# A graph attention layer: the turned one-hot matrix is compared on VectorE instead of transposed on TensorE

## The chip, the core and the metric

The kernel runs on one core of a Trainium2 chip. The metric is device time in microseconds (us) of one execution, the median of several. Engines are named as in the profile: PE is TensorE (matmuls; PEld its weight loads), DVE is VectorE, ACT is ScalarE, POOL is GpSimd, SP is SyncE, and SPq and POOLq are the instruction streams from which those two issue transfers. PSUM is the accumulator memory that TensorE writes, SBUF the on-chip working memory.

## The reference

There are 6250 nodes and 100000 edges, sorted by destination `dst`. The layer normalizes the nodes, projects them, and for each edge forms two attention scores per head, one from the source node and one from the edge's own features. Both are turned into weights by a softmax over the edges that share a destination, and the weighted sums of source rows and of projected edge rows are added to the node.

```python
h_src = (X @ W_src.T).reshape(n, H, D); h_dst = (X @ W_dst.T).reshape(n, H, D)
e_src = einsum('nhd,hd->nh', h_src, attn_src); e_dst = einsum('nhd,hd->nh', h_dst, attn_dst)
a  = edge_softmax(leaky_relu(e_src[src] + e_dst[dst]), dst, n)
h_neigh = segment_sum(a[:, :, None] * h_src[src], dst, num_segments=n)
h_edge = (X_edge @ W_edge.T).reshape(-1, H, D); e_edge = einsum('ehd,hd->eh', h_edge, attn_edge)
a2 = edge_softmax(leaky_relu(e_edge + e_dst[dst]), dst, n)
h_edge_agg = segment_sum(a2[:, :, None] * h_edge, dst, num_segments=n)
return x + h_dst + h_neigh + h_edge_agg        # X = relu(layernorm(x)), H = 4, D = 32
```

## The kernel before

**Node phase.** 49 tiles of 128 nodes, in 7 groups, are normalized (DVE), transposed and projected (PE), and copied out of PSUM (ACT). SP stores for each group the rows that will be gathered (`table`, L316), the destination scores (`edst`, L318), and two copies of the node rows (`base`, L309, and `out`, L311). The same SP queue has before that loaded the inputs, the marks, and the first three chunks of edges (L272 to L275).

**Edge phase.** The edges are cut into 49 chunks of 2048 edges, each of 16 tiles of 128 edges, in two halves of 8 tiles. Because `dst` is sorted, the edges of a half point into a window of 128 consecutive nodes, whose first node is in `hm_i[:, 0, :]`. Buffers rotate over three chunks (`BUFS = 3`). For each chunk:

- POOL issues 16 indirect transfers (L446), each of which gathers 128 rows of `table` by `src`. Before each it waits for the transfer eight before it (`LAG = 8`), and before a chunk for the buffer of three chunks earlier. No other instruction runs on POOL in this phase.
- SP loads the edge features `xe` (1 MB), the indices and the destination runs two chunks ahead, and `window` (the `edst` rows of the two windows), loads `base_rows` and stores the finished windows.
- DVE builds the one-hot matrix `hot` two chunks ahead (L841): edges on the partitions, nodes of the window along the row, by comparing a row of node numbers in PSUM with each edge's place in the window. It serves PE as the weights of the sums (L575).
- PE needs for the destination scores the same matrix turned: nodes on the partitions, edges along the row. `turn(c, i, q, m)` transposes four tiles of `hot` into PSUM (L516) and ACT's `turned_copy` (L684) copies them to `turned` in bf16, four times per chunk. `project` multiplies `xe` with the edge weights (L529) and `turned` with `window` (L530), in six packs, which ACT copies to `he` (L691). PE and ACT do this for chunk c + 1 at the end of their step for chunk c.
- `softmax(d)` on DVE begins with waits for all 16 gathers of its chunk and for `he` (first instruction L901). It scans the maxima of the runs, prepares the marks of the next chunk (`run_marks`: `same`, L848, and `keep`, L851), and forms the messages (L962 to L966) that PE sums in the next step. At its end, the second half of `hot` two chunks ahead is built.

The order on each engine is written by hand; engines meet only at semaphores. `steps_ps`, the row of node numbers that L841 reads, lies in PSUM; `same` and `keep`, which L851 reads and writes, lie in SBUF. After the last gather the last chunk's softmax and sums remain, and the last two windows are stored.

Of the kernel before, what the change touches and what calls it, by code (L numbers as in the profile page):

```python
# [25 lines left out]
I32 = mybir.dt.int32  # L26
# [4 lines left out]
P = 128  # L31
# [17 lines left out]
LAG = 8  # L49


def gnn_program(nc, x, src_t, dst_t, dst_runs, half_marks, tile_marks, dst_line, edge, w_src, w_dst, w_edge,
                a_src, a_dst, a_edge, out, nodes):
    node_tiles = x.shape[0] // P
    groups = node_tiles // NGRP
# [16 lines left out]
    with ctx:  # L72
        def sb(name, shape, dt=F32):
            return ctx.enter_context(nc.sbuf_tensor(name, shape, dt))
# [4 lines left out]
        def sem(name):  # L79
# [43 lines left out]
        hot_memory = sb("hot_memory", [P, max(BUFS * TILES * P, node_tiles * NROW)])  # L123
        hot = hot_memory[:, 0:BUFS * TILES * P].rearrange("p (q t f) -> p q t f", q=BUFS, t=TILES)
        rows_out = hot_memory[:, 0:node_tiles * NROW].rearrange("p (t f) -> p t f", f=NROW)
        turned = sb("turned", [P, TILES, P], BF16)
        he = sb("he", [P, BUFS, TILES, HROW])

# [78 lines left out]
            node_bn node_mv var_ready std_ready inv_ready normed_ready n_turned ht_ready n_proj node_rows  # L207
            split split_ready base_added table_out edst_out base_out fill_out
            marks_ready line_step unfit_ready order_turned order_known
            hot_ready turned_ready turned_out proj_ready he_ready same_ready keep_ready chain  # L210
            z_ready zt_ready ends_ready across_in across_ready start_ready shifted_ready drop_ready
            weights_ready rescale_ready diag_ready factors_ready wt_ready msg_ready
            agg_done agg_out carried final_link half_result result_ready windows_out
# [44 lines left out]
        def _(sp):  # L258
# [12 lines left out]
            def load(c, i, q):  # L271
# [3 lines left out]
                sp.dma_start(runs[:, q, :, :], dst_runs[bass.ds(c, 1), :, :].rearrange("a p (k e) -> (a p) k e", k=3)  # L275
                             ).then_inc(runs_in[q], 16)

            def load_windows(c, i, q):
                for s in range(2):
                    first = sp.value_load(hm_i[0:1, 0, bass.ds(2 * c + s, 1)], min_val=0, max_val=nodes)  # L280
                    sp.dma_start(window[:, q, s, :], edst[bass.ds(first, P), :]).then_inc(window_in[2 * q + s], 16)
# [11 lines left out]
            def load_base(c, i, q):  # L293
                for s in range(2):
                    first = sp.value_load(hm_i[0:1, 0, bass.ds(2 * c + s, 1)], min_val=0, max_val=nodes)
                    sp.dma_start(base_rows[:, q, s, :], base[bass.ds(first, P), :]).then_inc(base_in[q], 16)

            for c in range(BUFS):
                load(c, 0, c)

# [45 lines left out]

            def step(c, i, q):

                if isinstance(c, int) and c == 0:
                    return  # L350
                after = ahead(c, i, q, 2)
                if after:
                    hold(S["z_ready"], c)
                    hold(S["proj_ready"], c * len(packs))
                    load(*after)
                    load_windows(*after)
                hold(S["result_ready"], c - 2)
# [118 lines left out]
        def _(pe):  # L476
# [31 lines left out]
            node_project(node_tiles - 1, (node_tiles - 1) % 2)  # L508


            def turn(c, i, q, m):

                wait(pe, S["turned_out"], c * quads + m - 1)
                pe.wait_ge(S["hot_ready"], 2 * c + m // (quads // 2) + 1)
                for j in range(4):
                    last = pe.transpose(turn_ps[m % 2][:, j * P:(j + 1) * P], hot[:, q, 4 * m + j, :], ident[:, :])  # L516
                last.then_inc(S["turned_ready"], 1)

            def project(c, i, q, n):

                pe.wait_ge(S["turned_out"], c * quads + packs[n][-1] // 4 + 1)
                wait(pe, S["he_ready"], c * len(packs) + n - 1)
                if n == 0:
                    pe.wait_ge(x_in[q], 16 * (i + 1))
                    for s in range(2):
                        pe.wait_ge(window_in[2 * q + s], 16 * (i + 1))
                for j, t in enumerate(packs[n]):
                    o = j * HROW
                    pe.matmul(proj_ps[n % 2][:, o:o + ROW], xe[:, q, t, :], w_edge_t[:, :], start=True, stop=True)  # L529
                    last = pe.matmul(proj_ps[n % 2][:, o + ROW:o + HROW], turned[:, t, :],  # L530
                                     window[:, q, t // HALF, :], start=True, stop=True)
                last.then_inc(S["proj_ready"], 1)

            def front_rest(c, i, q):

                for n in range(len(packs)):
                    project(c, i, q, n)
                    if n + 2 < quads:
                        turn(c, i, q, n + 2)

            def turn_logits(d):
                pe.wait_ge(S["z_ready"], d + 1)
# [24 lines left out]
            def aggregate(d, q, s, t0, t1):  # L567


                u = 2 * d + s  # L570
                if t0 == 0:
                    pe.wait_ge(S["msg_ready"], u + 1)
                    wait(pe, S["agg_out"], u - 1)
                for t in range(s * HALF + t0, s * HALF + t1):
                    pe.matmul(agg_ps[s][:, 0:G * GC], hot[:, q, t, :], msg[:, t, :, :].rearrange("p g k -> p (g k)"),  # L575
                              start=(t == s * HALF), stop=False)
                if t1 < HALF:
                    return
                pe.wait_ge(S["carried"], d + 1)
                if s == 0:  # L580
                    carry = carry_in[:, :, :].rearrange("p g k -> p (g k)")
                else:
                    pe.wait_ge(S["agg_out"], u)
                    carry = agg_sb[:, 0, :]
                pe.matmul(agg_ps[s][:, 0:G * GC], carry_hot[:, s, :], carry, start=False, stop=True  # L585
                          ).then_inc(S["agg_done"], 1)

            def step(c, i, q):

                def sums_of(s, t0, t1):  # L590
                    if not (isinstance(c, int) and c == 0):
                        aggregate(c - 1, (q - 1) % BUFS, s, t0, t1)

                after = ahead(c, i, q, 1)
                sums_of(0, 0, 4)
                turn_logits(c)
                sums_of(0, 4, 6)
                gather_ends(c)
                sums_of(0, 6, HALF)
                if after:  # L600
                    turn(*after, 0)
                spread_starts(c)
                if after:
                    turn(*after, 1)
# [8 lines left out]
            turn(0, 0, 0, 0)  # L613
            turn(0, 0, 0, 1)
            front_rest(0, 0, 0)
            over(pe, chunks, BUFS, step)
            for s in range(2):
# [24 lines left out]
        def _(act):  # L642
# [35 lines left out]
            over(act, groups, 2, node_group)  # L678
            node_row(node_tiles - 1, (node_tiles - 1) % 2, (groups - 1) % 2, NGRP - 1)

            def turned_copy(c, i, q, m):
                act.wait_ge(S["turned_ready"], c * quads + m + 1)
                wait(act, S["proj_ready"], c * len(packs))
                act.activation(turned[:, 4 * m:4 * m + 4, :], turn_ps[m % 2][:, :].rearrange("p (a f) -> p a f", a=4),  # L684
                               ACT.Copy).then_inc(S["turned_out"], 1)

            def he_copy(c, i, q, n):
                if n == 0:
                    wait(act, S["msg_ready"], 2 * (c - BUFS + 1))
# [5 lines left out]
            def front_rest(c, i, q):  # L695
                for n in range(len(packs)):
                    he_copy(c, i, q, n)
                    if n + 2 < quads:
                        turned_copy(c, i, q, n + 2)

            def exps(d):
                act.wait_ge(S["drop_ready"], d + 1)
# [11 lines left out]

            def step(c, i, q):
                after = ahead(c, i, q, 1)
                if after:
                    turned_copy(*after, 0)
                    turned_copy(*after, 1)
                exps(c)  # L720
                for s in range(2):
                    if not (isinstance(c, int) and c == 0):
# [2 lines left out]
                    front_rest(*after)  # L725

            act.wait_ge(S["base_added"], groups)
            turned_copy(0, 0, 0, 0)
            turned_copy(0, 0, 0, 1)
            front_rest(0, 0, 0)  # L730
            over(act, chunks, BUFS, step)
            for s in range(2):
# [13 lines left out]
        def _(v):  # L746
# [41 lines left out]
            def node_group(g, i, q):  # L788
# [12 lines left out]
                if not (isinstance(g, int) and g == groups - 1):  # L801
# [15 lines left out]
            v.wait_ge(S["marks_ready"], 4)  # L817
# [3 lines left out]
            v.wait_ge(S["marks_ready"], 6)  # L821
# [17 lines left out]
            def one_hot(c, i, q, s):  # L839
                wait(v, S["agg_done"], 2 * (c - BUFS) + s + 1)  # L840
                v.tensor_tensor(hot[:, q, s * HALF:(s + 1) * HALF, :], bc(steps_ps, 1, HALF),  # L841
                                bc(rel[:, bass.ds((2 * c + s) * HALF, HALF)], 2, P), ALU.is_equal
                                ).then_inc(S["hot_ready"], 1)

            def run_marks(c, i, q):

# [39 lines left out]
            def softmax(d, i, q):  # L886
# [8 lines left out]
                    v.wait_ge(S["chain"], d * links + done[0])  # L895


                for t in range(TILES):
                    v.wait_ge(gather_sem[t], 16 * (d + 1))
                v.wait_ge(S["he_ready"], (d + 1) * len(packs))  # L900
# [84 lines left out]

            v.wait_ge(S["table_out"], 16 * groups)
            v.wait_ge(S["split_ready"], groups)
            for c in range(2):
                for s in range(2):
                    one_hot(c, 0, c, s)  # L990
# [135 lines left out]
```

## Time and profile before

| | us |
|---|---|
| median of 3 runs | 1087.06 (1083.92 to 1087.87) |
| the profiled execution | 1083.98 |
| its span in the trace | 1082.2 |
| PE, DVE, POOL, ACT busy | 918.2, 772.0, 766.9, 344.4 |

The profile is of one execution. Its page has the busy time of each engine, the chain of work that ended last, and the costliest groups of instructions by line. The trace behind it is asked for a line, a tile, the instructions of a stretch in order of time, or busy times by stretches. A gather's row on POOL ends before its data has landed: POOL is on it for 0.94 us, and it lands 2.5 us after the issue in the median.

### The profile page before, as it was taken

What the parts mean: (1) busy time and instruction counts of PE and PEld (TensorE: products, weight loads), DVE (VectorE), ACT (ScalarE), POOL (GpSimd) and SP (SyncE); (2) the same over time, 40 slices, a digit from 0 to 9 for tenths busy, and PEclk for the clock granted to TensorE, in tenths of its full rate; (3) what the DMA queues carried; (4) which work ended last, traced back from release to release, by engine and by line L of the source; (5) the groups of instructions that cost most, each with busy time, mean ns of one, the idle gap of its engine ahead of it and who ended that gap; (6) DMA issues with size and microseconds to landing.
All of it is one profiled execution on the core that took longest, in us unless ns stands there. A gap on an engine that the chain in (4) does not pass through costs nothing.

```text
span 1082.2 us, 22466 instructions
## 1 busy us (share of the span) xinstructions
PE 918.2 (85%) x5450; PEld 750.7 (69%) x5450; DVE 772.0 (71%) x1958; ACT 344.4 (32%) x847; POOL 766.9 (71%) x834
## 2 busy tenths in 40 slices
PE   6744898899898998988898898988888988988986
PEld 4434677677677776777786776777776767867764
DVE  6834577677777776786786776777867866867755
ACT  5712233233233233332332332332332322323320
POOL 2557777777777777777777777777777777777760
PEclk9966999999999899998999999999999998999998
DMA  9994345445445454454454454454444544544420
GB/s 290 219 186 114 105 118 161 113 119 157 111 131 145 111 142 134 114 158 116 116 160 112 116 161 110 119 158 111 136 140 111 148 129 113 154 121 115 117 58 15
DMA packets 119196, 142.42 MB, mean 132 GB/s; under 512 B 46336, under 2 KB 98944, under 8 KB 112896
## 3 DMA queue, kind: packets, MB, share of 16 engines
q1 hardware_dynamic: 93648, 89.07, 27.7%
q0 software_dynamic: 25088, 53.04, 20.8%
q8 instruction: 10, 0.16, 0.1%
q14 instruction: 18, 0.15, 0.0%
q10 hardware_dynamic: 432, 0.00, 0.0%
HBM read 125.59 MB, written 16.44 MB: 131 GB/s over the span
## 4 chain that ended last, share of the span: by engine, by line
issue 47%; DMA 21%; POOL 18%; SPq 5%; PE 4%; DVE 3%; POOLq 1%; DVEq 0%; ACT 0%
DMA rows<-table,idx 20%; POOL rows L446 18%; PE agg_ps L575 2%; SPq L318 1%; SPq L311 1%; SPq L316 1%; DVE msg L966 1%; DMA table<-hot_memory 1%; SPq L283 1%; SPq L309 1%; PE turn_ps L516 0%; PE agg_ps L585 0%; POOLq L445 0%; DVE scan_ps L901 0%; DVE wt_ps L912 0%
## 5 line engine op out<-in xcount | busy, mean ns | idle before, releaser
L446 POOL DMA_INDIRECT rows<-table,idx x784 | 741.2, 945 | 248.6 <-issue 207.3
L575 PE MATMUL agg_ps<-msg,hot_memory 128*128 128x264 f32 x1568 | 428.3, 414 | 0.3 <-DVE msg L966 0.3
L575 PEld LDWEIGHTS agg_ps<-msg,hot_memory 128*128 128x128 f32 x1568 | 299.8, 204 | 45.1 <-DVE msg L966 0.8
L529 PE MATMUL proj_ps<-w_edge_t,xe 128*128 128x132 f32 x1568 | 276.2, 313 | 0.9 <-DMA window<-edst 0.9
L529 PEld LDWEIGHTS proj_ps<-w_edge_t,xe 128*128 128x128 f32 x1568 | 244.2, 194 | 14.2 <-ACT turned L684 1.2
L684 ACT ACTIVATE turned<-turn_ps 128x512 bf16<-128x512 f32 x196 | 117.0, 597 | 422.6 <-PE turn_ps L516 419.2
L691 ACT ACTIVATE he<-proj_ps 128x432 f32<-128x432 f32 (+1 forms) x294 | 138.8, 489 | 109.6 <-PE proj_ps L530 108.2
L901 DVE TENSOR_REDUCE scan_ps<-he 128x64 f32<-128x192 f32 x49 | 18.6, 380 | 175.5 <-DMA rows<-table,idx 175.5
L516 PE MATMUL turn_ps<-ident,hot_memory 128*128 128x128 f32 x784 | 131.3, 293 | 12.2 <-DVE hot_memory L841 12.2
L530 PE MATMUL proj_ps<-window,turned 128*128 128x12 bf16 x784 | 134.8, 172 | 0.0
L841 DVE TENSOR_TENSOR hot_memory<-wt_ps,rel 128x1024 f32<-128x1024 f32 x98 | 119.0, 1217 | 10.6 <-DMA table<-hot_memory 10.6
L966 DVE TENSOR_TENSOR msg<-he,wt_ps 128x1024 f32<-128x1024 f32 x98 | 119.0, 1214 | 0.0
L963 DVE TENSOR_TENSOR msg<-rows,wt_ps 128x1024 f32<-128x1024 f32 x98 | 118.6, 1210 | 0.0
L516 PEld LDWEIGHTS turn_ps<-ident,hot_memory 128*128 128x128 f32 x784 | 93.2, 149 | 24.4 <-DVE hot_memory L841 12.5
L543 PE MATMUL scan_ps<-ident,z 128*128 128x128 f32 x49 | 17.3, 352 | 100.2 <-DVE z L906 100.1
L543 PEld LDWEIGHTS scan_ps<-ident,z 128*128 128x128 f32 x49 | 7.1, 146 | 120.3 <-DVE z L906 120.3
L713 ACT ACTIVATE agg_sb<-agg_ps 128x264 f32<-128x264 f32 x98 | 37.4, 382 | 136.2 <-PE agg_ps L585 131.3
L530 PEld LDWEIGHTS proj_ps<-window,turned 128*128 128x128 bf16 x784 | 77.4, 99 | 0.0
L585 PE MATMUL agg_ps<-carry_in,carry_hot 128*128 128x264 f32 x98 | 37.4, 471 | 0.0
L912 DVE TENSOR_TENSOR_SCAN wt_ps<-keep,scan_ps 128x128 f32<-128x128 f32 x49 | 21.0, 428 | 21.8 <-PE scan_ps L543 21.8
L549 PEld LDWEIGHTS scan_ps<-ends,group_sel 128*8 128x8 f32 x98 | 4.8, 89 | 42.9 <-DVE ends L915 42.9
L504 PE MATMUL proj_ps<-w_node,ht 128*128 128x264 f32 x98 | 34.2, 440 | 0.4 <-ACT ht L664 0.2
(107 smaller groups left out, 768.8 us busy)
## 6 DMA issues: line engine op xcount, KB each, us to landing
xe<-edge SPq DMA_DIRECT2D x49, 1024.0 KB
rows<-table,idx POOLq DMA_INDIRECT x784, 2.5
runs<-dst_runs SPq DMA_DIRECT2D x49, 192.0 KB
base_rows<-base SPq DMA_DIRECT2D x98, 64.0 KB
out<-result SPq DMA_DIRECT2D x98, 64.0 KB
table<-hot_memory SPq DMA_DIRECT2D x7, 462.0 KB, 8.4
base<-xn SPq DMA_DIRECT2D x7, 448.0 KB, 6.5
out<-xn SPq DMA_DIRECT2D x7, 448.0 KB, 6.5
```

Source lines behind the costliest of these rows:

```text
L446: g_.indirect_dma_start(out=rows[:, q, t, :], out_offset=None, in_=table[:, :], in_offset=bass.IndirectOffsetOnAxis(ap=idx[:, q, t:t + 1], ...
L516: last = pe.transpose(turn_ps[m % 2][:, j * P:(j + 1) * P], hot[:, q, 4 * m + j, :], ident[:, :])
L529: pe.matmul(proj_ps[n % 2][:, o:o + ROW], xe[:, q, t, :], w_edge_t[:, :], start=True, stop=True)
L530: last = pe.matmul(proj_ps[n % 2][:, o + ROW:o + HROW], turned[:, t, :], window[:, q, t // HALF, :], start=True, stop=True)
L575: pe.matmul(agg_ps[s][:, 0:G * GC], hot[:, q, t, :], msg[:, t, :, :].rearrange("p g k -> p (g k)"), start=(t == s * HALF), stop=False)
L585: pe.matmul(agg_ps[s][:, 0:G * GC], carry_hot[:, s, :], carry, start=False, stop=True).then_inc(S["agg_done"], 1)
L684: act.activation(turned[:, 4 * m:4 * m + 4, :], turn_ps[m % 2][:, :].rearrange("p (a f) -> p a f", a=4), ACT.Copy).then_inc(S["turned_out" ...
L691: act.activation(he[:, q, packs[n][0]:packs[n][-1] + 1, :], proj_ps[n % 2][:, 0:len(packs[n]) * HROW].rearrange("p (a f) -> p a f", f=HROW ...
L713: act.activation(agg_sb[:, s, :], agg_ps[s][:, 0:G * GC], ACT.Copy).then_inc(S["agg_out"], 1)
L841: v.tensor_tensor(hot[:, q, s * HALF:(s + 1) * HALF, :], bc(steps_ps, 1, HALF), bc(rel[:, bass.ds((2 * c + s) * HALF, HALF)], 2, P), ALU.i ...
L963: v.tensor_tensor(msg[:, a:b, 0:HEADS, 0:DH], rows[:, q, a:b, 0:P].rearrange("p t (h k) -> p t h k", k=DH), w[:, :, 0:HEADS, :].to_broadca ...
L966: v.tensor_tensor(msg[:, a:b, HEADS:G, 0:DH], he[:, q, a:b, 0:P].rearrange("p t (h k) -> p t h k", k=DH), w[:, :, HEADS:G, :].to_broadcast ...
```

## The change

The turned matrix is no longer made from `hot`. The destinations of a chunk, 2048 integers, are loaded by one transfer to all 128 partitions (`load_row`, 128 times the same 8 KB), and DVE compares them with `node_id`, a column with the node that each partition stands for, one instruction per half chunk (`turned_hot`: 1024 integers in, 1024 bf16 values out, one number per partition as the other operand). PE's transpositions and ACT's copies of one-hots go. `turned` and `dst_row` have one buffer each: `turned_hot(d + 1)` stands at the head of `softmax(d)`, ahead of the waits for the gathers, and waits for the row and for PE to have projected chunk d; `load_row(c + 1)` stands at the head of SP's step for chunk c and waits for both compares of chunk c. The first row is loaded ahead of the first three chunks of edges, and `turned_hot(0)` runs once `table` has been stored.

```diff
+        dst_row = sb("dst_row", [P, CHUNK], I32)
+        node_id = sb("node_id", [P, halves])
+            def load_row(c):
+                sp.dma_start(dst_row[:, :], dst_rows[bass.ds(c, 1), :].to_broadcast([P, CHUNK])
+                             ).then_inc(S["row_in"], 16)
+            load_row(0)
             for c in range(BUFS):
                 load(c, 0, c)
             def step(c, i, q):                                    # SP
+                if ahead(c, i, q, 1):
+                    hold(S["turned_ready"], 2 * c + 2)
+                    load_row(c + 1)
...
-            def turn(c, i, q, m):                                 # PE
-                wait(pe, S["turned_out"], c * quads + m - 1)
-                pe.wait_ge(S["hot_ready"], 2 * c + m // (quads // 2) + 1)
-                for j in range(4):
-                    last = pe.transpose(turn_ps[m % 2][:, j * P:(j + 1) * P], hot[:, q, 4 * m + j, :], ident[:, :])
-                last.then_inc(S["turned_ready"], 1)
             def project(c, i, q, n):
-                pe.wait_ge(S["turned_out"], c * quads + packs[n][-1] // 4 + 1)
+                pe.wait_ge(S["turned_ready"], 2 * c + packs[n][-1] // HALF + 1)
...
-            def turned_copy(c, i, q, m):                          # ACT
-                act.wait_ge(S["turned_ready"], c * quads + m + 1)
-                wait(act, S["proj_ready"], c * len(packs))
-                act.activation(turned[:, 4 * m:4 * m + 4, :], turn_ps[m % 2][:, :].rearrange("p (a f) -> p a f", a=4),
-                               ACT.Copy).then_inc(S["turned_out"], 1)
...
+            v.tensor_scalar(node_id[:, :], hm_i[:, 0, :], iota_col[:, 0:1], None, ALU.add).then_inc(S["marks_ready"], 1)
+            def turned_hot(c):                                    # DVE
+                v.wait_ge(S["row_in"], 16 * (c + 1))
+                wait(v, S["proj_ready"], c * len(packs))
+                for s in range(2):
+                    ins = v.tensor_scalar(turned[:, s * HALF:(s + 1) * HALF, :].rearrange("p t e -> p (t e)"),
+                                          dst_row[:, s * HALF * P:(s + 1) * HALF * P],
+                                          node_id[:, bass.ds(2 * c + s, 1)], None, ALU.is_equal)
+                    ins.then_inc(S["turned_ready"], 1)
...
+                if ahead(d, i, q, 1):                             # DVE, head of softmax(d)
+                    turned_hot(d + 1)
                 for t in range(TILES):
                     v.wait_ge(gather_sem[t], 16 * (d + 1))
```

## Rows read from the trace of the kernel before

**Rows 1.** The page: the chain that ended last, by engine; costliest groups by line.

```profile
issue 47%; DMA 21%; POOL 18%; SPq 5%; PE 4%; DVE 3%; POOLq 1%; DVEq 0%; ACT 0%
...
L446 POOL DMA_INDIRECT rows<-table,idx x784 | 741.2, 945 | 248.6 <-issue 207.3
...
L684 ACT ACTIVATE turned<-turn_ps 128x512 bf16<-128x512 f32 x196 | 117.0, 597 | 422.6 <-PE turn_ps L516 419.2
...
L516 PE MATMUL turn_ps<-ident,hot_memory 128*128 128x128 f32 x784 | 131.3, 293 | 12.2 <-DVE hot_memory L841 12.2
```

**Rows 2.** Timeline (start, length in us): POOL's first gathers, two of one chunk, the last.

```profile
69.88 1.13 POOL L446 DMA_INDIRECT rows<-table,idx  x1 [9.95 <-DMA table<-hot_memory]
...
517.53 0.94 POOL L446 DMA_INDIRECT rows<-table,idx  x1 [0.30 <-issue]
...
539.99 0.94 POOL L446 DMA_INDIRECT rows<-table,idx  x1 [0.30 <-issue]
...
1048.87 0.94 POOL L446 DMA_INDIRECT rows<-table,idx  x1 [0.30 <-issue]
```

**Rows 3.** Waits of DVE between 100 and 1040 us: total, times, longest.

```profile
DVE scan_ps L901 <- DMA rows<-table,idx: 150.8, 47, 4.1
```

**Rows 4.** Timeline of DVE and PE, 526 to 537 us.

```profile
526.44 1.22 DVE L841 TENSOR_TENSOR hot_memory<-wt_ps,rel 128x1024 f32<-128x1024 f32 x1
...
527.78 0.47 PE L529 MATMUL proj_ps<-w_edge_t,xe 128*128 128x132 f32 x2
...
531.47 0.38 DVE L901 TENSOR_REDUCE scan_ps<-he 128x64 f32<-128x192 f32 x1 [3.81 <-DMA rows<-table,idx]
...
536.55 0.42 DVE L882 TENSOR_TENSOR result<-other,wt_ps 128x256 f32<-128x256 f32 x1
```

**Rows 5.** Timeline of DVE, 49 to 55 us.

```profile
52.15 1.01 DVE L819 TENSOR_SCALAR tile_keep<-tile_keep 8x1568 f32<-8x1568 f32 x1
```

**Rows 6.** Timeline of POOL, 45 to 55 us.

```profile
45.25 2.08 POOL L428 TENSOR_TENSOR xn<-xn,he 128x896 f32<-128x896 f32 x1
...
52.40 0.83 POOL L420 CAST edst_parts<-edst_rest 128x28 bf16<-128x28 f32 x1
...
54.34 0.21 POOL L420 CAST edst_parts<-edst_rest 128x28 bf16<-128x28 f32 x1
```

**Rows 7.** Timeline of DVE: the node rows' normalization with POOL idle, and beside L428.

```profile
8.56 1.88 DVE L795 TENSOR_SCALAR normal<-xn,moments,spread 128x128 f32<-128x128 f32 x7
...
45.80 3.15 DVE L795 TENSOR_SCALAR normal<-xn,moments,spread 128x128 f32<-128x128 f32 x7
```

**Rows 8.** Timeline of DVE: `keep` in three chunks.

```profile
220.41 0.29 DVE L851 TENSOR_SCALAR keep<-same 128x256 f32<-128x256 f32 x1
...
260.76 0.50 DVE L851 TENSOR_SCALAR keep<-same 128x256 f32<-128x256 f32 x1
...
321.31 0.29 DVE L851 TENSOR_SCALAR keep<-same 128x256 f32<-128x256 f32 x1
```

**Rows 9.** Timeline of POOL beside these three.

```profile
220.03 1.17 POOL L446 DMA_INDIRECT rows<-table,idx  x1 [0.30 <-issue]
...
260.20 0.95 POOL L446 DMA_INDIRECT rows<-table,idx  x1 [0.30 <-issue]
...
321.38 1.04 POOL L446 DMA_INDIRECT rows<-table,idx  x1 [0.30 <-issue]
```

**Rows 10.** Stretches: us, then busy (and count) of PE, PEld, DVE, ACT, POOL; PEclk, DMA share, GB/s.

```profile
24.00:28.00 4.00, 4.00 (x19) 2.45 (x17) 2.92 (x13) 3.56 (x19) 3.12 (x6) 1.00 1.01 355
...
60.00:64.00 4.00, 0.00 (x0) 0.00 (x0) 0.00 (x0) 0.00 (x0) 0.00 (x0) 0.50 1.20 220
...
510.00:515.00 5.00, 4.41 (x23) 3.17 (x24) 2.78 (x12) 0.71 (x2) 3.77 (x4) 1.00 0.24 54
```

**Rows 11.** Timeline of SP's queue: a load of `xe`; a step's last stores.

```profile
502.33 0.35 SPq L273 DMA_DIRECT2D xe<-edge  x1
...
537.96 2.16 SPq L345 DMA_DIRECT2D out<-result  x2
```

More of the change, by code:

```diff
@@ L49, with gnn_program @@
 LAG = 8
-def gnn_program(nc, x, src_t, dst_t, dst_runs, half_marks, tile_marks, dst_line, edge, w_src, w_dst, w_edge,
+def gnn_program(nc, x, src_t, dst_t, dst_runs, half_marks, tile_marks, dst_line, dst_rows, edge, w_src, w_dst, w_edge,
                 a_src, a_dst, a_edge, out, nodes):
@@ L209, in gnn_program @@
             marks_ready line_step unfit_ready order_turned order_known
-            hot_ready turned_ready turned_out proj_ready he_ready same_ready keep_ready chain
+            hot_ready row_in turned_ready proj_ready he_ready same_ready keep_ready chain
             z_ready zt_ready ends_ready across_in across_ready start_ready shifted_ready drop_ready
@@ L537, in front_rest @@
                     project(c, i, q, n)
-                    if n + 2 < quads:
-                        turn(c, i, q, n + 2)
             def turn_logits(d):
@@ L571, in aggregate @@
                 if t0 == 0:
+                    pe.wait_ge(S["hot_ready"], u + 1)
                     pe.wait_ge(S["msg_ready"], u + 1)
@@ L599, in step @@
                 sums_of(0, 6, HALF)
-                if after:
-                    turn(*after, 0)
                 spread_starts(c)
-                if after:
-                    turn(*after, 1)
                 sums_of(1, 0, HALF // 2)
@@ L612, in _ @@
             pe.matmul(wt_ps[0:1, 0:P], unfit[:, :], ident[:, :], start=True, stop=True).then_inc(S["order_turned"], 1)
-            turn(0, 0, 0, 0)
-            turn(0, 0, 0, 1)
             front_rest(0, 0, 0)
@@ L697, in front_rest @@
                     he_copy(c, i, q, n)
-                    if n + 2 < quads:
-                        turned_copy(c, i, q, n + 2)
             def exps(d):
@@ L716, in step @@
                 after = ahead(c, i, q, 1)
-                if after:
-                    turned_copy(*after, 0)
-                    turned_copy(*after, 1)
                 exps(c)
@@ L727, in _ @@
             act.wait_ge(S["base_added"], groups)
-            turned_copy(0, 0, 0, 0)
-            turned_copy(0, 0, 0, 1)
             front_rest(0, 0, 0)
@@ L816, in _ @@
             v.tensor_tensor(goes_on[:, :], hm_i[:, 1, :], hm_i[:, 0, :], ALU.is_equal).then_inc(S["marks_ready"], 1)
-            v.wait_ge(S["marks_ready"], 4)
+            v.tensor_scalar(node_id[:, :], hm_i[:, 0, :], iota_col[:, 0:1], None, ALU.add).then_inc(S["marks_ready"], 1)
+            v.wait_ge(S["marks_ready"], 5)
             v.tensor_tensor(carry_sel[:, :], carry_sel[:, :], goes_on[:, :], ALU.mult).then_inc(S["marks_ready"], 1)
@@ L820, in _ @@
                             ).then_inc(S["marks_ready"], 1)
-            v.wait_ge(S["marks_ready"], 6)
+            v.wait_ge(S["marks_ready"], 7)
             v.tensor_tensor(line_steps, line[:, 1:tiles + 1], line[:, 0:tiles], ALU.subtract).then_inc(S["line_step"], 1)
@@ L987, in _ @@
             v.wait_ge(S["split_ready"], groups)
+            turned_hot(0)
             for c in range(2):
@@ L1115 @@
         "dst_runs": runs.reshape(chunks, P, 3 * P), "half_marks": np.ascontiguousarray(half_marks),
-        "tile_marks": np.ascontiguousarray(tile_marks), "dst_line": dst_line, "edge": edge,
+        "tile_marks": np.ascontiguousarray(tile_marks), "dst_line": dst_line,
+        "dst_rows": np.ascontiguousarray(here.reshape(chunks, CHUNK)), "edge": edge,
         "w_src": a["L0_gnn_W_src"], "w_dst": a["L0_gnn_W_dst"], "w_edge": a["L0_gnn_W_edge"],
```

## The prediction

> **What bounds the kernel now.** I read the page first: the chain that ended last, then the costliest groups. The chain is "issue" 47%, DMA 21% and POOL 18% [rows 1]; "issue" is time without a visible cause, so I looked at the line behind it, the gather. POOL shows 784 of them at 945 ns [rows 1]. The timeline shows how they follow each other: 0.94 us of work, 0.30 us of idle "issue", again and again; from 517.53 to 539.99 there are 18 steps, so one per 1.248 us [rows 2]. From the first gather at 69.88 to the last at 1048.87 there are 783 steps in 978.99 us, 1.250 each [rows 2]. So nearly 979 us of the 1082 are one engine's fixed beat, 16 beats or 20.0 us a chunk. The rest is the stretch up to the first gather, 70 us, and some 33 us of tail.
>
> The waits of DVE say the same from the other side: it waits before L901 for the gathers in every chunk, 150.8 us in 47 times, 3.2 us each [rows 3]. DVE, PE and ACT have room; POOL has none. The groups that the change takes away, 131 us of PE and 117 us of ACT [rows 1], stand beside this beat, so their removal is worth nothing: PE's and ACT's queues only get more idle time. What is worth something is any edit that touches POOL's beat, the way to the first gather, or the tail.
>
> **The change part by part.**
>
> *Removed: 784 transpositions, 196 copies.* 0 us, hidden by the beat. The tail has none of them (they are done for the chunk ahead), so it stays as it is. PE's extra wait for `hot` is met long before, since `hot` is built two chunks ahead.
>
> *Added on DVE: 98 compares of 1024 elements.* Place first. `turned_hot(d + 1)` follows L841, which ends at 527.66, and the gathers let L901 start at 531.47 [rows 4]. PE's projection of chunk d, for which it also waits, is in its last pair of matmuls at 527.78 to 528.25 [rows 4], and loses transpositions ahead of them. So it falls into DVE's 3.2 us gap [rows 3]. Its length: the trace has no compare with these operands. From below and above: L819 is a tensor_scalar from SBUF to SBUF over 1568 elements in 1.01 us [rows 5], L851 the same kind over 256 in 0.29 us [rows 8], which makes 0.55 ns per element and for 1024 elements 0.29 + 768 x 0.00055 = 0.71 us; L841 reads PSUM and takes 1.22 us for 1024 [rows 4]. I take 0.71, since the new instruction has both ends in SBUF and one tensor operand like L819 and L851. The pair is then 1.4 us (at most 2.4) in a gap of 3.2: 0 us on DVE itself. Without that cover a chunk would lose the 1.4 us, but it would need the gap to shrink by more than half.
>
> *What the compares do to POOL.* This is where I see the price. DVE instructions at the rate of 0.55 ns per element and POOL instructions exclude each other. A CAST on POOL of 0.21 us took 0.83 beside L819: it started at 52.40, L819 ended at 53.16, the CAST at 53.23 [rows 5, 6]. With a per-partition operand it is no different: L795, which has two, takes 1.88 us for seven when POOL is idle and 3.15 when it starts inside POOL's L428 [rows 6, 7]. And a gather is touched in the same way, though not through its whole length. Three meetings of `keep` with a gather give its map [rows 8, 9]. Started 0.38 us into a gather, `keep` ran at once to 0.67 and the gather took 1.17 instead of 0.94: 0.23 longer, so POOL wanted the port at 0.67 - 0.23 = 0.44. Started at 0.56, `keep` itself took 0.50 instead of 0.29: it got the port at 0.77. Started 0.07 before a gather, it ended 0.22 into it and the gather took 0.10 longer: a first short need at 0.12. So on the beat of 1.25 us there are two places where POOL wants the port, a point at 0.12 and a stretch from 0.44 to 0.77, and all that is held past their beginning is added to the beat; since the beat has no slack, it is added to the kernel.
>
> A compare holds the port 0.71 us and two follow each other. By where the first starts: (a) from 0.12 to 0.44 (26% of the beat), it ends on average at 0.99, 0.55 late; POOL takes its 0.33 us stretch, the second compare goes at once after it and ends at 0.77 + 0.71 = 1.48, 0.11 past the next point at 1.37; sum 0.66. (b) 0.44 to 0.77 (26%): DVE waits to 0.77, 0.11 late at the next point, then the second compare covers 0.71 of which POOL could have used the first 0.32 for the way to its stretch: 0.39; sum 0.50. (c) 0.77 to 1.37 (48%): on average 1.07 + 0.71 - 1.37 = 0.41, and again 0.39; sum 0.80. The mean is 0.17 + 0.13 + 0.38 = 0.69 us per pair. DVE's chain starts with the landing of a gather, whose distance from the beat varies, so I take even shares. 48 pairs lie inside the gathers' time: 33 us.
>
> Bounds. Above: if POOL gets nothing between the two compares, the port is held 1.42 us; the same three cases give 1.26, 0.82 and 1.12, mean 1.08, 52 us. Below: the same reckoning for the 49 `keep` of 0.29 us gives 2 x 0.145 x 0.29/1.25 = 0.067 each, 3.3 us in all, while the trace shows 978.99 - 783 x 1.2478 = 2.0 us of excess over the beat, 60% of it [rows 2]. By that measure the 33 are 20.
>
> The Trainium skill (SBUF — State Buffer, section "Who interferes with whom") has the rule behind this: a VectorE instruction in a two-port mode and GpSimd have one port pair under an exclusive lock for the whole instruction, and descriptors for GpSimd's transfers are among what is blocked; the page measured release at VectorE's end plus about 115 ns. The rows agree on the lock; on the release the CAST, which ended 0.07 us after L819, shows no such addition. With the page's 115 ns at roughly two blocks a pair, an estimate from its figure, the sum would be 11 us higher.
>
> *Added on SP: 49 loads of 1 MB, `load_row`.* In the loop they are not on the path. SP's step ends at 540.12 and issues `load_row` for two chunks on there, whose compare stands 20 us after 527.7, at 547.6 [rows 4, 11]. An equal amount, `xe`, issued at 502.33, is through before the rate falls back to 54 GB/s at 510 [rows 10, 11]: 5 to 7 us. So the row is in at 546 to 548, about when it is wanted, and DVE's gap covers 2 us more. A gather has 8 beats, 10 us, to land before POOL waits for it. Loads of `idx` and `xe` behind the row are for a chunk two on. 0 us, between 0 and what the rival below gives.
>
> *At the start* the load is on the path. From 60 to 64 us no engine works and the transfers are at a share of 1.20 [rows 10]: the first gather waits for `table` [rows 2] and `table` for everything in front of it on the same queue, to which one more MB comes. While the like `xe` loads run, 355 GB/s are moved, at the end 220 [rows 10]: 1.05 MB are 3.0 or 4.8 us. Below, 0 if a gap in the queue takes it. I take 3.5, nearer to the loads' own rate. `node_id` and `turned_hot(0)` come before DVE has anything due: 0.
>
> *Sum*, against the profiled execution: 1083.98 + 33 + 3.5 = 1120.5 us. That execution lies 3 us under the median of the three runs (1087.06), so a median would come out between 1120 and 1124; I say 1121.
>
> **The rivals.**
>
> *The compare runs at one element a cycle (not slower).* Integers in and bf16 out may keep DVE from the fast rate; then it takes L841's 1.22 us, uses one port, and POOL is not touched. For it: no row has this pair of types. Against: the fast rows differ from the slow ones only in operands and places. 2.4 us still fit into 3.2. Only the start remains: 1083.98 + 3.5 = 1087.5, no measurable change. It decides from one thing, whether the compare is seen at 1.2 us or 0.7.
>
> The Trainium skill (VectorE: DVE Perf Modes, "What auto-detection actually checks") makes two elements a cycle depend, for one tensor operand, on both ends in SBUF and even sizes, not on the type. By this the rival falls; no row of this trace has integers in such an instruction.
>
> *POOL gets nothing between the compares:* 52 us instead of 33, 1139.5. For it: the compares follow without a wait. Against: nothing in the trace shows two such in a row beside a waiting POOL.
>
> *The row load becomes the bound.* 128 partitions read the same 8 KB. The loop is: result at 537.0, stores to 540.1, issue 0.5, transfer t, compares 1.4, then 5.5 from L901 to the result: 10.5 + t, against a chunk of 20.0 + 0.7. It decides from t = 10 us, less than 105 GB/s. At t = 12 a chunk is 22.5 us, 1084 + 3.5 + 48 x 2.5 = 1207. Against: at 5 to 7 us for `xe` there is a factor of nearly two.
>
> **Chances.** Forecast (fast compares, POOL gets in between, 0.4 to 0.9 us a pair): 66%. POOL shut out: 14%. One element a cycle: 13%. Row load the bound: 4%. What I can't name: 3%, two of them faster and one slower. The range runs from 1084 + 0 + 20 = 1104 to 1087 + 4 + 52 = 1143 and leaves out the third, fourth and last. What a measurement of this kernel can tell from no change is 0.5%, 5.4 us. Slower by more: 85%; within: 13%; faster: 2%.
>
> **What would show it.** The compare at 0.7 us, some at 1.0 where they wait; gathers of 1.2 to 1.6 us once or twice a chunk at the time of the compares and 0.94 elsewhere; a beat of 1.29 on the mean; first gather at 73 instead of 70; DVE's wait for the gathers no shorter than 1.5 us; PE and ACT with 130 and 117 us less work. The forecast is wrong if the compares show 1.2 us, or if the gathers' lengths don't change beside compares of 0.7.

## The result and the profile after

The changed kernel takes 1098.07 us (median of 4 runs, 1097.57 to 1100.67), the kernel before 1085.49 in the same comparison (4 runs, 1083.17 to 1087.87): a ratio of 1.0121, interval 1.0090 to 1.0151. It is 13 us slower. 1121 was forecast, 1104 to 1143 as the range: the sign and the place were right, the size was nearly three times too large.

The page of the changed kernel: its chain by engine, then groups (line, engine, operation, shapes, count; busy us, mean ns; idle before and its releaser).

```profile
DMA 39%; issue 36%; POOL 18%; DVE 3%; PE 2%; POOLq 1%; ACT 0%; SPq 0%; DVEq 0%
...
L456 POOL DMA_INDIRECT rows<-table,idx x784 | 754.4, 962 | 250.6 <-issue 196.6
...
L833 DVE TENSOR_SCALAR turned<-dst_row,node_id 128x1024 bf16<-128x1024 int32 x98 | 71.3, 768 | 32.0 <-DMA dst_row<-dst_rows 13.2
```

The chain is still the gathers, now at 962 ns in the mean instead of 945 [rows 1]. The compares take 0.77 us: the fast rate, as taken. The groups of 131 us on PE and 117 us on ACT are gone and the time is longer, so they stood beside the beat.

The changed kernel's timeline, POOL (start, length, us): first and last gather.

```profile
71.98 1.53 POOL L456 DMA_INDIRECT rows<-table,idx  x1 [11.98 <-DMA table<-hot_memory]
...
1064.08 0.94 POOL L456 DMA_INDIRECT rows<-table,idx  x1 [0.30 <-issue]
```

Against [rows 2] that divides the difference of the two profiled spans, 1096.0 - 1082.2 = 13.8 us: the first gather is 2.1 us later, the 783 steps take 992.10 instead of 978.99, 13.1 more, and the tail is 31.9 instead of 33.3, 1.4 less. Spread over the pairs of compares that is 13.1/48 = 0.27 us, where 0.69 was forecast. Not all of it is lost beside the pairs, as is shown below.

The same timeline, POOL and DVE, beside three pairs.

```profile
254.66 1.45 DVE L833 TENSOR_SCALAR turned<-dst_row,node_id 128x1024 bf16<-128x1024 int32 x2
255.24 1.01 POOL L456 DMA_INDIRECT rows<-table,idx  x1 [0.30 <-issue]
256.56 0.94 POOL L456 DMA_INDIRECT rows<-table,idx  x1 [0.30 <-DMA rows<-table,idx]
...
335.94 0.75 DVE L833 TENSOR_SCALAR turned<-dst_row,node_id 128x1024 bf16<-128x1024 int32 x1
336.10 1.40 POOL L456 DMA_INDIRECT rows<-table,idx  x1 [0.30 <-issue]
337.81 0.94 POOL L456 DMA_INDIRECT rows<-table,idx  x1 [0.30 <-issue]
...
399.61 1.21 POOL L456 DMA_INDIRECT rows<-table,idx  x1 [0.31 <-issue]
399.95 1.42 DVE L833 TENSOR_SCALAR turned<-dst_row,node_id 128x1024 bf16<-128x1024 int32 x2 [0.65 <-PE proj_ps L532]
401.12 1.06 POOL L456 DMA_INDIRECT rows<-table,idx  x1 [0.30 <-issue]
```

These are the cases (b), (c) and (a) of the prediction. A pair that starts at 0.66 of the beat, and waits a moment, costs the next gather 0.07 us and the one after nothing; it was priced at 0.50. A pair that starts 0.16 before a gather costs it 0.46; priced at 0.80. A pair that starts 0.34 into a gather costs it 0.27 and the next 0.12; priced at 0.66. Read anew, POOL has two needs in a beat. The first is not later than 0.12: what is held past it is lost (335.94 + 0.75 = 336.69, 0.59 into the gather, 0.47 past 0.12; lost 0.46). The second is asked for at 0.46 (a compare that started at 0.45 ran at once, one at 0.47 waited) but may be served as late as 0.81: the compare from 399.95 held the port to 400.70, 1.09 into the gather, and the loss was 0.27, not 1.09 - 0.44 = 0.65. There the gather ends 0.12 us after the compare. The ten pairs that start 0.09 to 0.45 into a gather fit this: the one at 359.17 starts 0.12 into the gather of 359.05, its first compare ends at 0.87, and the gather takes 1.00, 0.06 longer.

Where then did the map's stretch from 0.44 come from? From one meeting, `keep` at 220.41 [rows 8, 9]. The row of the kernel before that stands right ahead of it on DVE:

```profile
219.97 0.41 DVE L848 TENSOR_TENSOR same<-runs 128x256 f32<-128x256 int32 x1
```

`same` ran from before the gather of 220.03 until 0.35 into it, 0.23 past 0.12, and 0.23 is what that gather lost. A second meeting, at 639.83, has the same offsets and the same 1.17 us. `keep` always follows `same` at the same distance, so these meetings alone do not tell the two apart; but `keep` ended 0.67 into the gather, and by the compares a hold that ends before 0.81 costs nothing. So the loss goes to `same`, which reads two tensors from SBUF. By the Trainium skill (SBUF — State Buffer, "Who interferes with whom") a VectorE instruction with two SBUF inputs contends with a GpSimd instruction that reads SBUF; these two meetings agree, 0.23 us each.

The changed kernel has more of them. One, of POOL and DVE:

```profile
610.75 1.30 POOL L456 DMA_INDIRECT rows<-table,idx  x1 [0.30 <-issue]
610.83 0.40 DVE L841 TENSOR_TENSOR same<-runs 128x256 f32<-128x256 int32 x1
```

`same` ends 0.48 into the gather, 0.36 past 0.12, and the gather takes 0.36 longer. In the kernel before, `same` held 3 gathers past 0.12 and cost 0.5 us in all; in the changed one, whose pairs shift it in the beat, 15 gathers and 3.6 us, each the end of `same` less 0.12 to within 0.01 us. That divides the 13.1 us once more: 9.9 are lost in gathers beside the 48 pairs, 0.21 a pair; 0.4 in the first gather, which takes 1.53 instead of 1.13 beside `turned_hot(0)`; and about 3 are the further meetings of `same`. (These parts are sums over single gathers and fit the total to 0.4 us.)

DVE's waits for the gathers between 100 and 1040 us, of the changed kernel:

```profile
DVE scan_ps L896 <- DMA rows<-table,idx: 78.7, 37, 3.1
```

150.8 us before [rows 3], 1.5 us less per chunk: the pair went into the gap, as costed.

### The profile page after: what moved, and what is told of

Its sections match the earlier page's. It is cut to its first block, busy times and chain, and to the rows that moved or that the text cites. A ratio compares the mean times of both kernels' runs of the same rounds, so it can differ in the third digit from the quotient of the medians.

```text
span 1096.0 us, 20450 instructions
## 1 busy us (share of the span) xinstructions
PE 883.3 (81%) x4666; PEld 693.3 (63%) x4666; DVE 842.6 (77%) x2057; ACT 231.9 (21%) x651; POOL 780.2 (71%) x834
## 4 chain that ended last, share of the span: by engine, by line
DMA 39%; issue 36%; POOL 18%; DVE 3%; PE 2%; POOLq 1%; ACT 0%; SPq 0%; DVEq 0%
DMA rows<-table,idx 38%; POOL rows L456 17%; DVE normal L777 2%; PE proj_ps L514 1%; PE agg_ps L576 1%; DMA table<-hot_memory 1%; DMA xn<-x 0%; POOL xn L438 0%; PE turn_ps L505 0%; POOLq L455 0%; POOL edst_parts L430 0%; ACT he L671 0%; POOL edst_rest L434 0%; SPq L318 0%; DVE bn L745 0%
## 5 line engine op out<-in xcount | busy, mean ns | idle before, releaser
L456 POOL DMA_INDIRECT rows<-table,idx x784 | 754.4, 962 | 250.6 <-issue 196.6
L576 PE MATMUL agg_ps<-msg,hot_memory 128*128 128x264 f32 x1568 | 467.9, 443 | 0.4 <-issue 0.4
L576 PEld LDWEIGHTS agg_ps<-msg,hot_memory 128*128 128x128 f32 x1568 | 320.8, 218 | 56.4 <-issue 1.5
L531 PEld LDWEIGHTS proj_ps<-w_edge_t,xe 128*128 128x128 f32 x1568 | 248.7, 197 | 33.3 <-issue 17.9
L691 ACT ACTIVATE rescale<-drop 8x1 f32<-8x1 f32 x49 | 9.9, 202 | 529.3 <-DVE drop L938 529.3
L833 DVE TENSOR_SCALAR turned<-dst_row,node_id 128x1024 bf16<-128x1024 int32 x98 | 71.3, 768 | 32.0 <-DMA dst_row<-dst_rows 13.2
L957 DVE COPY msg<-wt_ps 128x64 f32<-128x64 f32 x98 | 26.3, 268 | 23.4 <-PE wt_ps L565 22.7
L561 PEld LDWEIGHTS scan_ps<-rescale_diag,ones 8*128 8x128 f32 x98 | 15.9, 201 | 40.4 <-DVE rescale_diag L945 34.4
L586 PE MATMUL agg_ps<-carry_in,carry_hot 128*128 128x264 f32 x98 | 39.9, 498 | 0.0
L561 PE MATMUL scan_ps<-rescale_diag,ones 8*128 8x8 f32 x98 | 20.4, 278 | 18.0 <-DVE rescale_diag L945 17.9
```

What stands on the lines that cost most here:

```text
L456: g_.indirect_dma_start(out=rows[:, q, t, :], out_offset=None, in_=table[:, :], in_offset=bass.IndirectOffsetOnAxis(ap=idx[:, q, t:t + 1], ...
L561: pe.matmul(scan_ps[:, P + 4 * TILES:P + 4 * TILES + G], ones8[:, :], rescale_diag[:, :], start=True, stop=True).then_inc(S["factors_ready ...
L833: ins = v.tensor_scalar(turned[:, s * HALF:(s + 1) * HALF, :].rearrange("p t e -> p (t e)"), dst_row[:, s * HALF * P:(s + 1) * HALF * P], ...
```

## The experiments

In the table, the beat's excess is what the 783 steps take beyond 783 x 1.2478 us, from the first and last gather of each profile; the gap is DVE's wait for gathers per chunk (total over 47 chunks).

| kernel | median, us | ratio to before | first gather | excess | gap |
|---|---|---|---|---|---|
| before | 1085.49 | 1 | 69.88 | 2.0 | 3.2 |
| changed | 1098.07 | 1.0121 (1.0090 to 1.0151) | 71.98 | 15.1 | 1.7 |
| node ids in PSUM | 1087.13 | 1.0017 (1.0004 to 1.0029) | 72.23 | 2.2 | 0.7 |
| before, with compares alone | 1097.13 | 1.0106 (1.0077 to 1.0134) | 71.17 | 13.9 | 1.1 |
| first row late | 1095.18 | 1.0102 (1.0074 to 1.0130) | 70.61 | 12.9 | 1.7 |
| 1024 and 16 | 1093.57 | 1.0077 (1.0061 to 1.0094) | 72.08 | 10.3 | 2.2 |
| one of 2048 | 1119.80 | 1.0317 (1.0296 to 1.0338) | 73.04 | 36.6 | 2.2 |
| four of 512 | 1103.10 | 1.0159 (1.0130 to 1.0189) | 73.05 | 20.1 | 1.6 |
| eight of 256 | 1088.57 | 1.0027 (1.0016 to 1.0038) | 72.19 | 5.5 | 0.7 |
| 384, 640, 384, 640 | 1105.38 | 1.0143 (1.0126 to 1.0160) | 76.62 | 17.1 | 1.6 |
| 640, 384, 640, 384 | 1095.30 | 1.0088 (1.0071 to 1.0105) | 72.61 | 10.3 | 1.4 |

The run with 384 first and the last three below ran on a chip on which the kernel before took 1090.06 us; only their ratios compare with the others.

**Node ids in PSUM.** One compare with the same work, without the fast rate.

```diff
-                    ins = v.tensor_scalar(turned[...], dst_row[...], node_id[:, bass.ds(2 * c + s, 1)], None, ALU.is_equal)
+                    v.tensor_tensor(turned[...], dst_row[...],
+                                    node_ps[:, bass.ds(2 * c + s, 1)].to_broadcast([P, HALF * P]), ALU.is_equal)
```

> The changed kernel with the node ids of the compare in PSUM, so that it is a tensor_tensor with one SBUF input (1.22 us like the one-hot compare) instead of a tensor_scalar. Row loads and everything else as in the changed kernel. Port theory (the compare's fast rate takes a port that the gathers need): the beat goes back from 1.267 to 1.250 us, gathers of over 1.0 us are gone, last gather some 13 us earlier, 1085 to 1087 in all, with DVE's wait for the gathers shorter by 1 us a chunk. Rival (the 49 MB of row loads slow the gathers): still 1097 to 1099.

Groups of its page:

```profile
L457 POOL DMA_INDIRECT rows<-table,idx x784 | 741.5, 946 | 250.8 <-issue 197.2
...
L833 DVE TENSOR_TENSOR turned<-dst_row,turn_ps 128x1024 bf16<-128x1024 int32 x98 | 115.3, 1218 | 15.4 <-DMA dst_row<-dst_rows 11.8
```

The compares are 0.45 us longer each, the gathers are back at 946 ns, and the kernel is 11 us faster than the changed one. All row loads are still there, so they cost the beat nothing. This is what was expected from the port.

**The compares alone in the kernel before.**

```diff
+        spare = sb("spare", [P, TILES, P], BF16)
+            def turned_hot(c):        # called at the head of softmax(c - 1)
+                for s in range(2):
+                    v.tensor_scalar(spare[half s], fixed[half s], iota_col[:, 0:1], None, ALU.is_equal)
```

> The kernel before with the compares added and nothing else: two a chunk at the head of softmax, of 1024 words that lie fixed in SBUF, into a tile that nobody reads. Transpositions, copies stay, no row loads. Port theory: 13 to 15 us more than before, all in the beat, first gather still at 70. Rival (row loads): no change, 1085.

11.9 us of excess more than before, with the compares as the only addition, and 12 us in the median, a little under the 13 to 15 expected. 8.2 of them are lost beside the pairs after the first and most of the rest at `same`, which here holds 15 gathers for 4.1 us. With the run above, compares that hold the port, and the `same` that they shift, are settled as the cause of the beat's part, and the loads as no part of it.

**The first row's place.**

```diff
-            load_row(0)
             for c in range(BUFS):
                 load(c, 0, c)
...
             over(sp, groups, 2, store_rows)
+            load_row(0)
```

> The changed kernel with the first row load behind the last table store instead of ahead of the first edge loads. If the first gather is late by the load's place in the queue: first gather at 70 instead of 72 and 2 us less, 1096. If that was scatter between executions: 1098.

The first gather is at 70.6. The seven profiles of comparable runs with the row at the front have it at 71.98 to 73.05, mean 72.5; the three without at 69.88, 71.17 and 70.61, mean 70.6. So the row's place costs some 1.9 us, as was expected; it rests on the one profile of this run and on the scatter of the others, since the intervals of the two ratios overlap.

**What the second compare is worth.** The second of each pair cut to 16 elements.

> The changed kernel with the second compare of each pair cut from 1024 to 16 elements (the turned matrix of second halves is left out, so that half of the scores is wrong). The map read after the result (POOL needs the port at 0.12 us into a gather, and from 0.46 for something that a compare can cover until 0.81) makes the second compare nearly free: 13 instead of 15 us by a reckoning over even starts, so 1 to 3 us less than the changed kernel, 1096. The map of the prediction (a stretch that must begin at 0.44) made the second compare worth more than half of the pair: then 6 to 8 us less, 1091.

4.8 us less excess, between the 1 to 3 of the new map and the 6 to 8 of the old one. It is not the price of the second compares, which single meetings give. Here is a pair whose second compare is cut, again 0.16 ahead of a gather:

```profile
396.06 0.90 DVE L835 TENSOR_SCALAR turned<-dst_row,node_id 128x1024 bf16<-128x1024 int32 x2
396.22 1.40 POOL L456 DMA_INDIRECT rows<-table,idx  x1 [0.30 <-DMA rows<-table,idx]
```

The gather takes 1.40 as beside the whole pair of 335.94: there the second compare costs nothing. It costs nothing in case (b) either, 0.08 a pair with and without it. In case (a) the gather behind the pair takes 0.94 instead of 1.05: 0.11 in each of ten pairs, 1.1 us in all, which is the new map's size. The rest of the 4.8 us is a matter of places: first compares that meet POOL elsewhere (13 pairs of case (c) lose 0.31 each instead of 0.41, those of case (a) 0.06 instead of 0.16 in the gather that they start in), 0.4 in the very first gather, and 1.1 less at `same`. So a difference of two totals mixes what an instruction costs with what it shifts.

**One compare instead of two.**

```diff
-                for s in range(2):
-                    ins = v.tensor_scalar(turned[half s], dst_row[half s], node_id[...], None, ALU.is_equal)
+                v.tensor_scalar(turned[:, :, :].rearrange("p t e -> p (t e)"), dst_row[:, :],
+                                node_id[:, bass.ds(2 * c, 1)], None, ALU.is_equal).then_inc(S["turned_ready"], 2)
```

> The changed kernel with one compare of 2048 elements per chunk instead of two of 1024 (both halves against the first half's node ids, so half of the scores is wrong). If the port is held for the whole instruction and given to POOL between two: the hold of 1.25 us costs 0.56 to 1.25 us wherever it starts, 38 us by the reckoning over even starts where two halves give 15: some 20 to 25 us more than the changed kernel, 1120. Rival (the port is given up inside an instruction, or its length doesn't matter): 1098 to 1102.

Its timeline, DVE and POOL:

```profile
464.86 1.28 DVE L832 TENSOR_SCALAR turned<-dst_row,node_id 128x2048 bf16<-128x2048 int32 x1
465.03 1.93 POOL L456 DMA_INDIRECT rows<-table,idx  x1 [0.30 <-issue]
```

The compare ends at 466.14, 1.11 into the gather; 1.11 - 0.12 = 0.99 us late, and the gather took 1.93 instead of 0.94. The port is held through the whole instruction, and the 1120 expected from that came. The same 2048 elements in two pieces cost 13 us, in one 34.6: between two pieces POOL gets its turn.

**Four of 512 and eight of 256.**

> The changed kernel with four compares of 512 elements per chunk (0.44 us each). By the same reckoning 10 us instead of 15, since each is held shorter past a need: 4 to 6 us less than the changed kernel, 1093. By the map of the prediction 24 instead of 33: 9 less, 1089. If only the total time of holding counts: same or 1 to 2 more.

> The changed kernel with eight compares of 256 elements per chunk (0.29 us each, 2.3 in all, about DVE's gap). The reckoning gives 13 us, 2 less than with two halves: the fixed part of each compare eats what the shorter hold gives back; 1094 to 1098. By the map of the prediction 34, 1 more than two halves: 1099.

Both missed. Four pieces cost 18 us, more than two; eight cost 3.5. The new map lacked something. In most chunks the four of 512 show one pattern: started or released at 0.70, they end at 1.19, 1.58, 0.73 and 1.12 of the beat, and the gather takes 1.25. Is it the number of pieces, or where they end?

**The same four sizes in two orders.**

```diff
-                        a, n = s * HALF * P + r * HALF * P // 2, HALF * P // 2
+                    for r, n in ((0, 384), (384, 640)):       # other run: ((0, 640), (640, 384))
```

> The changed kernel with four compares per chunk of 384, 640, 384 and 640 elements instead of 512 each. With 512 each, most chunks fell into one pattern: the third and fourth compare follow each other just before POOL asks again, and POOL waits for the fourth, 0.30 us. If that is a matter of the distance of 0.40 us between equal compares, other sizes break it and the cost lies between that of eight and of two compares, 5 to 13 us over the kernel before, 1090 to 1098. If four compares in a row cost more as such, 1101 to 1105 as with 512.

That didn't tell the two apart. The second and the fourth compare end where they did, since 384 + 640 = 2 x 512. The other order moves the ends of the first and the third:

> The changed kernel with compares of 640, 384, 640 and 384 elements: the same four sizes and the same 1.7 us as 384 first, in the other order. From the usual start at 0.70 the compares then end at about 1.26, 1.58, 0.80 and 1.12 on the beat instead of 1.13, 1.58, 0.66 and 1.12. If what counts is whether a compare ends while POOL asks (from the start of a gather, 1.25, to 0.12, and from 0.46 to 0.81), POOL gets in at 1.26 and at 0.80, and the 0.30 us of these chunks goes: 3 to 7 us over the kernel before. If four compares cost 17 us by their number or their total, 1.3 to 1.6% over it as with 384 first.

The timelines: the order with 384 first (DVE, POOL); then, as a fence of its own, the eight of 256.

```profile
584.69 1.69 DVE L835 TENSOR_SCALAR turned<-dst_row,node_id 128x384 bf16<-128x384 int32 x4
585.26 1.24 POOL L456 DMA_INDIRECT rows<-table,idx  x1 [0.30 <-issue]
```

```profile
535.83 2.45 DVE L835 TENSOR_SCALAR turned<-dst_row,node_id 128x256 bf16<-128x256 int32 x8
...
536.44 0.95 POOL L456 DMA_INDIRECT rows<-table,idx  x1 [0.31 <-issue]
537.69 0.95 POOL L456 DMA_INDIRECT rows<-table,idx  x1 [0.30 <-DMA rows<-table,idx]
```

With 640 first, compares that start at 0.70 end at 1.26, 1.64, 0.85 and 1.18, and the gather beside them takes 0.97 instead of 1.24: the pattern's 0.30 us is gone. The excess fell from 17.1 to 10.3 us with the same number, sizes and total of compares. (The two ran on different chips; an undisturbed gather takes 0.94 on both.) That is 8.3 over before, a little above the 3 to 7 that was expected: chunks that start elsewhere meet POOL in other places (0.20 us in several), and `same` costs 2.9 instead of 0.5. So where the ends fall decides. In both patterns the loss is the end of the compare behind which POOL got in, less 0.81: 1.12 - 0.81 = 0.31 behind the fourth, 0.85 - 0.81 = 0.04 behind the third. What lets POOL in at some ends and not at others within 0.1 us isn't settled: in the eight of 256, 2.3 us of nearly unbroken compares, both gathers beside them take 0.95.

**The way to the first gather.** Since that stretch is work of the queue, two moves were tried in both kernels: the loads of the second and third chunk behind the last table store, and then the stores of `base` and `out` too.

```diff
-            for c in range(BUFS):
-                load(c, 0, c)
+            load(0, 0, 0)
...
             over(sp, groups, 2, store_rows)
+            for c in range(1, BUFS):
+                load(c, 0, c)
```

| kernel | median, us | ratio to before | first gather |
|---|---|---|---|
| before, loads late | 1080.36 | 0.9961 (0.9946 to 0.9977) | 65.13 |
| node ids in PSUM, row and loads late | 1081.32 | 0.9916 (0.9898 to 0.9933) | 67.24 |
| before, loads and stores late | 1080.69 | 0.9906 (0.9890 to 0.9923) | 65.64 |
| node ids in PSUM, row, loads and stores late | 1079.76 | 0.9905 (0.9888 to 0.9921) | 66.13 |

> The kernel before with the loads of the second and third chunk (2.4 MB) behind the last table store instead of ahead of the first. If the way to the first gather is bound by the amount in the queue: at the 2 us per MB that the first row load cost, first gather 5 us earlier, at 65; at the 220 to 355 GB/s of the stretch 7 to 11 us earlier; 1075 to 1081 in all. Rival (node phase on ACT and PE sets the end, the queue only follows): no change, 1085.

> The changed kernel with the node ids in PSUM, and the first row and the second and third chunk's edges loaded behind the last table store. If both effects add: the 1087 of the node ids in PSUM less the 5 us that the late loads gave the kernel before, 1082; first gather at 65 to 66. If DVE's gap, now 0.7 us, or the later rows push the first chunks: 1084 to 1087.

> The kernel before with the second and third chunk's loads and all stores of base and out (6.3 MB) behind the last table store. The last node rows are ready at 55 us and the queue is then empty: first gather at 60 to 62, 1075 to 1077. Rival: the moved stores hold up the first chunk's window rows or the base rows of chunk 0, and the gain is lost in the first chunks: 1080 or more with gathers or DVE waiting between 60 and 120.

> The same moves in the changed kernel with node ids in PSUM. 1082 less what the late stores give the kernel before, 1077 to 1079; against the kernel before with the same moves 1 to 3 us slower, since nothing that the change takes away stands on the beat.

The loads' move brings the first gather 4.8 us forward, as expected, and beats both kernels. The stores' move should have brought it to 60 to 62 and left it at 65.6. The queue was no longer what it waited for: the last table store was issued at 55.3 and itself took 9.4 us, until about 65.

```profile
55.29 0.37 SPq L315 DMA_DIRECT2D table<-hot_memory  x1
```

With the base and out stores still in front of it the last table stores took 7.7 to 8.5 us in the kernel before; why this one took 9.4 isn't settled. Three of the four runs, all but the kernel before with late loads, are from the slower chip, where the first gather with everything in front stood at 76.62, so more was to be had there. That is why 1081.32 for the 1082 expected is no confirmation, and why whether the stores add anything to the loads isn't settled. With both moves, the kernel before and the changed one with node ids in PSUM are equal, 0.9906 and 0.9905; 1 to 3 us more were expected of the second.

## Why the prediction was wrong in size

- *The bound*: right. The beat sets the time; what left PE and ACT brought nothing, DVE's gap took the compares.
- *The fast rate*: right, 0.75 us at the median for the 0.71 taken. By the Trainium skill (VectorE: DVE Perf Modes, "What auto-detection actually checks") one tensor operand with both ends in SBUF suffices for it, given even sizes. The trace agrees: 0.75 us for 1024 elements, integers in and bf16 out, where one element a cycle would be 1.22.
- *That compares and gathers exclude each other, and only at certain places of the beat*: right, shown by the run with node ids in PSUM and by the compares alone.
- *The cost per pair, 0.69 us*: this is the step that failed; the gathers beside a pair lose 0.21. The sentence "so POOL wanted the port at 0.67 - 0.23 = 0.44" took a loss that belonged to the instruction ahead, `same`. With a need from 0.44 the second compare of a pair was 0.39 us in cases (b) and (c); it is 0 in the pairs shown. In case (a) the first compare was 0.55 and is 0.18 on average (its end less 0.81). With the new needs and the prediction's shares the three cases give (a) 0.29, (b) 0.08, (c) 0.41 and a mean of 0.29; measured are (a) 0.27 in 10 pairs, (b) 0.08 in 25 and (c) 0.41 in 13. The check in the prediction, 3.3 us reckoned for `keep` and 2.0 in the trace, already said 60%; I took it for an end of the range instead of a fault of the map. And the 2.0 are not all of `keep`: gather by gather it accounts for 0.4, in six, and `same` for 0.5.
- *What the pairs shift*: put at nothing. They move `same` in the beat, and its meetings with gathers cost 3.6 us instead of 0.5. This brought the total to 13.1 us, nearer to the forecast than the pairs by themselves.
- *Even shares of starts*: not so. 25 of 48 pairs started between 0.47 and 0.70, the cheapest case, where 26% were assumed; with even shares the measured prices would give 0.29 instead of 0.21.
- *POOL gets in between two compares*: right for two of 1024; one of 2048 shows what it would cost otherwise.
- *The start, 3.5 us*: 1.9, nearer to its lower end. The range's low end, 1104, was 20 + 0 over the profiled execution, and the measured sum was 13.1 + 2.1 - 1.4.
- *The tail*, taken as unchanged, was 1.4 us shorter. It lies between 31.9 and 34.9 us in the runs on this change; in the longest, of the compares alone, PE's granted clock was 0.50 (1.2 GHz) for 8 us of it, in the changed kernel it was 1.00 (2.4 GHz) as long as PE worked. It was not followed up.

## What to carry to other kernels

When one engine runs at a fixed beat, an instruction elsewhere is priced by what it does to that beat, not by its own length: here 1.22 us a compare cost nothing and 0.75 us cost 11 us in all. Before a meeting of two instructions is taken as a map, look at the instruction ahead of each, and require a second meeting at another offset; and if a reckoning overshoots on the instances that are there, mend it before it is used on new ones. And what an added instruction shifts is read apart from what it costs itself, meeting by meeting. An operand in PSUM was a cheap way here to keep a compare off the port that the gathers need.

## What the runs showed of the hardware

- Compares from SBUF to SBUF took 1.28 us for 2048 elements and 0.75 for 1024, with 32-bit integers in and bf16 out; with the node ids in PSUM, 1.22 for 1024.
- A gather whose port is held is late by the end of the holding instruction less 0.12 or less 0.81 of its own time, to within 0.02 us in the meetings shown. It holds for compares with one operand in SBUF at the fast rate and for `same`, which compares two tensors from SBUF: 15 gathers of the changed kernel are late by its end less 0.12, to within 0.01 us.
- The cost of the same 2048 elements, what they shift included, was 34.6, 13.1, 18.1 and 3.5 us in 1, 2, 4 and 8 pieces, and 15.1 or 8.3 in four unequal pieces, by their order alone: splitting helps, but not in step with the number of pieces.
